# Score matmuls of two heads issued alternately in an eight-core attention stack

### What is the reference?

```python
def _mha(q, k, v):
    attn = jax.nn.softmax(jnp.einsum('bhqd,bhkd->bhqk', q, k) * SCALE, axis=-1)
    out = jnp.einsum('bhqk,bhkd->bhqd', attn, v)
    ...
for i in range(DEPTH):          # 4
    h = _ln(x, ln1_g[i], ln1_b[i])
    q, k, v = jnp.split(h @ w_qkv[i], 3, axis=-1)
    x = _mha(_heads(q), _heads(k), _heads(v)) @ w_sa_o[i] + b_sa_o[i] + x
    h = _ln(x, ln2_g[i], ln2_b[i])
    q = h @ w_q[i]
    k, v = jnp.split(context @ w_kv[i], 2, axis=-1)
    x = _mha(_heads(q), _heads(k), _heads(v)) @ w_ca_o[i] + b_ca_o[i] + x
    ...                         # feed-forward with gelu
```

### Which lines change?

A pair of scores jobs is issued as one: the even job only waits for its bank, and the odd one, which now follows it directly in TensorE's list, issues the matmuls of both heads, alternately, each into its own bank. Both heads are announced together by the last matmul. In TensorE's list all pairs of `ss` and `s` are brought together; in VectorE's, one `res.ca.0` moves ahead of `s.24`.

```diff
-LAYER_PE = ("... ss.0 ss.1 qk.6 qk.7 =sv.0.0 st.0 ss.2 st.1 ss.3 sv.1.0 =sv.0.1 ss.4 ss.5 st.2 st.3 sp.0 sp.1 ss.6 st.4 ss.7 ...
-    "s.0 s.1 q.3 k.4 s.2 t.0 s.3 k.5 s.4 t.1 t.2 v.1.4 s.5 p.0 s.6 t.3 t.4 s.7 k.6 s.8 t.5 p.1 k.7 s.9 "
-    "p.2 t.6 s.10 t.7 t.8 s.11 p.3 t.9 s.12 k.8 s.13 t.10 k.9 s.14 p.4 t.11 t.12 s.15 k.10 s.16 k.11 t.13 "
-    "s.17 p.5 t.14 s.18 t.15 p.6 t.16 s.19 s.20 p.7 t.17 s.21 k.12 s.22 t.18 k.13 p.8 s.23 t.19 k.14 k.15 "
...
+LAYER_PE = ("... ss.0 ss.1 qk.6 qk.7 =sv.0.0 st.0 st.1 ss.2 ss.3 sv.1.0 =sv.0.1 ss.4 ss.5 st.2 st.3 sp.0 sp.1 st.4 ss.6 ss.7 ...
+    "... s.0 s.1 q.3 k.4 t.0 s.2 s.3 "
+    "k.5 t.1 t.2 v.1.4 s.4 s.5 p.0 t.3 t.4 s.6 s.7 k.6 t.5 p.1 k.7 s.8 s.9 p.2 t.6 t.7 t.8 s.10 s.11 p.3 t.9 k.8 "
+    "s.12 s.13 t.10 k.9 p.4 t.11 t.12 s.14 s.15 k.10 k.11 t.13 s.16 s.17 p.5 t.14 t.15 p.6 t.16 s.18 s.19 p.7 t.17 "
+    "s.20 s.21 k.12 t.18 k.13 p.8 s.22 s.23 t.19 k.14 k.15 t.21 p.9 y.ca.0.0.8 t.20 t.22 t.23 p.10 s.24 s.25 p.11 "
+    "t.24 s.26 s.27 +v.0.0 t.25 s.28 s.29 t.26 p.12 t.27 s.30 s.31 t.28 p.13 t.29 ...
...
LAYER_DVE
-    "s.23 r.22 n.22 k.14 r.23 k.15 n.23 s.24 res.ca.0 s.25 ...
+    "s.23 r.22 n.22 k.14 r.23 k.15 n.23 res.ca.0 s.24 s.25 ...
@@ -580,11 +580,15 @@
                     for c in range(4):
                         await_emptied(pe, pj_done, PJ_USE, ("qk", l, 4 * half + c))
                     await_free(pe, sc_done, SC_USE, job)
-                    rows, tt = slice(64 * a, 64 * a + 64), slice(b * T, (b + 1) * T)
+                    if a == 0:
+                        continue
+                    tt = slice(b * T, (b + 1) * T)
                     for c in range(4):
-                        last = nc.tensor.matmul(SC[SC_USE[job][0]][0:T, c * T:(c + 1) * T], qT[rows, 4 * half + c, tt],
-                                                kT[rows, 4 * half + c, tt], start=True, stop=True)
-                    last.then_inc(ready[kind], 1)
+                        for even in (1, 0):
+                            rows, bank = slice(64 * a - 64 * even, 64 * a - 64 * even + 64), SC_USE[kind, l, s - even][0]
+                            last = nc.tensor.matmul(SC[bank][0:T, c * T:(c + 1) * T], qT[rows, 4 * half + c, tt],
+                                                    kT[rows, 4 * half + c, tt], start=True, stop=True)
+                    last.then_inc(ready[kind], 2)
                 elif kind == "st":
                     _, l, s = job
                     pe.wait_ge(probs_scaled, SCALED["ss", l, s])
@@ -671,9 +675,15 @@
                         pe.wait_ge(q_split, POOL_NTH["qs", l, hp])
                         await_emptied(pe, pj_done, PJ_USE, ("k", l, hp))
                     await_free(pe, sc_done, SC_USE, job)
-                    rows, qs, ks = slice(64 * a, 64 * a + 64), hp % Q_RING, hp % K_RING
-                    three(SC[SC_USE[job][0]][0:T, 0:SP], qzh[rows, qs, :], qzl[rows, qs, :], Kh[rows, ks, :], Kl[rows, ks, :],
-                          True, True).then_inc(ready[kind], 1)
+                    if a == 0:
+                        continue
+                    qs, ks = hp % Q_RING, hp % K_RING
+                    for n, (q, k) in enumerate(((qzh, Kh), (qzh, Kl), (qzl, Kh))):
+                        for even in (1, 0):
+                            rows, bank = slice(64 - 64 * even, 128 - 64 * even), SC_USE[kind, l, h - even][0]
+                            last = nc.tensor.matmul(SC[bank][0:T, 0:SP], q[rows, qs, :], k[rows, ks, :],
+                                                    start=n == 0, stop=n == 2)
+                    last.then_inc(ready[kind], 2)
                 elif kind == "t":
                     _, l, h = job
                     pe.wait_ge(probs_scaled, SCALED["s", l, h])
```

More of the change, by code:

```diff
@@ L87 @@
 START_POOL = "res.in.0 res.in.1 w.ca_v.0 w.ca_k.0"
-LAYER_PE = ("qk.5 qk.0 qk.1 qk.3 qk.2 qk.4 ss.0 ss.1 qk.6 qk.7 =sv.0.0 st.0 ss.2 st.1 ss.3 sv.1.0 =sv.0.1 ss.4 "
[9 rows of a table removed]
+LAYER_PE = ("qk.5 qk.0 qk.1 qk.3 qk.2 qk.4 ss.0 ss.1 qk.6 qk.7 =sv.0.0 st.0 st.1 ss.2 ss.3 sv.1.0 =sv.0.1 ss.4 ss.5 st.2 "
[9 rows of a table added]
 LAYER_ACT = ("qk.5 qk.0 qk.1 qk.3 qk.2 =w.sa_o.1 =w.sa_o.0 qk.4 ss.0 qk.6 ss.1 qk.7 st.0 w.ff_1.1 ss.2 ss.3 "
```

### What did one profiled run look like?

One profiled execution on the slowest core, in us unless ns is written; L12 is line 12 of the kernel. 1 busy time (PEld: TensorE's weight loads), 2 busy tenths in 40 slices (PEclk: granted clock), 3 DMA queues, 4 the chain that ended last, 5 costly groups with the idle time before them and its releaser, 6 DMA issues.

```text
span 748.8 us, 15442 instructions; the slowest of 8 cores (726.7 to 749.6 us)
## 1 busy us (share of the span) xinstructions
PE 656.5 (88%) x4388; PEld 531.2 (71%) x4388; DVE 440.8 (59%) x968; ACT 410.2 (55%) x1083; POOL 218.3 (29%) x241
## 2 busy tenths in 40 slices
PE   0798999989889889989979989998979989999975
PEld 0587767768777777677868867776868767776854
DVE  4448566664637756763653557675462766676455
ACT  4575556455448556553546547564545647666231
POOL 2125333250233431432031434333022344341010
PEclk9989989687989989785998599996899899999998
DMA  8333320101222330111211222021031232000000
GB/s 217 129 111 94 89 85 2 57 29 57 80 97 63 95 98 13 39 48 57 63 57 57 92 91 86 5 83 57 1 119 57 91 93 85 2 31 1 20 1 13
DMA packets 14913, 48.03 MB, mean 64 GB/s; under 512 B 1797, under 2 KB 3714, under 8 KB 14834
## 3 DMA queue, kind: packets, MB, share of 16 engines
q1 hardware_dynamic: 14834, 47.06, 20.0%
HBM read 46.82 MB, written 0.23 MB: 63 GB/s over the span
## 4 chain that ended last, share of the span: by engine, by line
PE 67%; DVE 11%; issue 9%; ACT 7%; POOL 3%; DMA 1%; DVEq 0%; ACTq 0%; POOLq 0%; SPq 0%
PE turned L502 10%; PE proj L493 9%; PE scores L493 8%; PE proj L495 7%; PE proj L494 6%; PE attn L701 6%; PE scores L495 5%; PE scores L494 5%; PE scores L585 3%; DVE probs L991 2%; ACT probs L829 2%; DVE x_normed L954 2%; DVE probs L994 2%; PE proj L510 1%; PE proj L509 1%
## 5 line engine op out<-in xcount | busy, mean ns | idle before, releaser
L461 POOL TENSOR_TENSOR w_low<-stage,w_high 128x1024 fp32r<-128x1024 f32 x50 | 118.7, 2378 | 190.8 <-ACT w_high L815 190.8
L973 DVE TENSOR_REDUCE minus_max<-scores 112x1 f32<-112x375 f32 (+1 forms) x160 | 89.1, 560 | 118.6 <-PE scores L495 70.0
L829 ACT ACTIVATE probs<-scores,minus_max 112x112 f32<-112x112 f32 (+1 forms) x258 | 118.3, 470 | 70.5 <-DVE minus_max L973 35.4
L502 PE MATMUL turned<-ident,probs 112*125 112x112 f32 (+1 forms) x518 | 98.0, 317 | 18.6 <-DVE probs L991 10.7
L815 ACT ACTIVATE probsT<-turned 125x336 f32<-125x336 f32 (+1 forms) x146 | 65.3, 461 | 82.1 <-PE turned L502 81.2
L502 PEld LDWEIGHTS turned<-ident,probs 112*125 112x125 f32 (+1 forms) x518 | 74.1, 200 | 47.7 <-issue 43.9
L991 DVE TENSOR_SCALAR probs<-probs,row_sums_inv 112x375 f32<-112x375 f32 x128 | 82.9, 652 | 8.7 <-DVE row_sums_inv L982 0.8
L815 ACT ACTIVATE w_high<-stage 128x1024 fp32r<-128x1024 f32 x78 | 81.5, 1062 | 5.5 <-PE scores L495 2.8
L493 PE MATMUL proj<-hT_high,w_high 128*128 128x224 f32 x256 | 73.6, 287 | 10.1 <-ACT kT L815 2.6
L453 POOL TENSOR_TENSOR rstd<-var_eps,minus_half 112x1 f32<-112x1 f32 x30 | 19.3, 643 | 185.6 <-DVE var_eps L951 185.6
L494 PE MATMUL proj<-hT_low,w_high 128*128 128x224 f32 x256 | 71.5, 279 | 0.0
(11 more groups left out here) (162 smaller groups left out, 1436.2 us busy)
## 6 DMA issues: line engine op xcount, KB each, us to landing
stage<-weights SPq DMA_DIRECT2D x78, 512.0 KB, 3.4
values<-weights SPq DMA_DIRECT2D x4, 512.0 KB, 10.6
out_bias<-rows SPq DMA_DIRECT2D x12, 112.0 KB, 3.8
values<-ctx_t SPq DMA_DIRECT2D x2, 376.0 KB, 6.6
qT<-weights SPq DMA_DIRECT2D x1, 512.0 KB, 13.7
kT<-weights SPq DMA_DIRECT2D x1, 512.0 KB, 14.2
X<-x SPq DMA_DIRECT2D x1, 224.0 KB, 2.6
values<-rows SPq DMA_DIRECT2D x2, 112.0 KB
```

Source lines behind the costliest of these rows:

```text
L461: nc.gpsimd.tensor_tensor(WL[:, slot_of(n), :], stages[stage_of(n)], WH[:, slot_of(n), :].bitcast(F32), ALU.subtract) \
L502: return nc.tensor.transpose(o, src, ident[0:n, 0:n])
L829: last = nc.scalar.activation(P[:, m % P_RING, c * n:c * n + n], SC[bank][0:T, c * n:c * n + n], ACT.Exp, bias=nb[:, bank, c:c + 1], scale ...
L973: nc.vector.tensor_reduce(nb[:, bank, 0:heads], SC[bank][0:T, 0:heads * n].rearrange("p (c t) -> p c t", c=heads), AX.X, ALU.min).then_inc ...
```

### How long did it take before?

| what | value |
|---|---|
| time, median of 3 (lowest to highest) | 751.21 us (740.61 to 756.88) |
| the page's profiled core | span 748.8 us |
| the 8 cores of the profiled execution | 726.7 to 749.6 us, mean granted clock 0.889 to 0.927 |
| busy share, PE / DVE / ACT / POOL | 88% / 59% / 55% / 29% |
| chain that ended last | PE 67%, DVE 11%, issue 9%, ACT 7% |
| core 3, 290 to 320 us (cross-attention): PE / DVE / ACT busy, clock | 28.83 / 21.08 / 20.92 us, 1.00 |
| core 3, 640 to 685 us (cross-attention): PE / DVE / ACT busy, clock | 43.15 / 32.77 / 27.49 us, 1.00 |
| core 3, 100 to 130 us (cross-attention): PE / DVE / ACT busy, clock | 29.78 / 11.76 / 13.47 us, 0.53 |

### Did it help?

Slower: a run takes 5.6% more time than it did.

The changed kernel takes 790.77 us (784.51 to 793.67) against 751.0 us before: 1.056 times the time, 95% interval 1.047 to 1.066. It is slower by 5.6%. The ratios in this document leave out the few executions in which one die ran at a lower clock, so that they can differ in the third digit from the quotient of two medians.

A forecast was written before the change was run, and what follows sets the result against it. TensorE was taken to bound the kernel: 51 us of its time saved, less 22 us given back at the pairs and a few more on clock, left 27 us net, for 724 us (702 to 745).

The forecast's parts named there:

- 51 us less work: TensorE's scores matmuls: 39 us saved by joining cross-attention heads plus 12 us in self-attention, together 51 us.
- A joined pair costs what one head does: Cross-attention scores on TensorE: two heads overlap in the time of one, saving 56 x 0.69 = 39 us.
- What leaves TensorE there leaves the path: At the scores, TensorE sets the time, so its 51 us saved shorten the kernel until the softmax engines hold it.
- The pair gate: At the scores, a pair needs both banks free, so starts after the second head's exp; gives back 0.35 us each, 22 us.
- worst case: At the scores, TensorE waits 1 us or more in each of 80 pairs, 80 us against 51; time near 780 us.
- A few more on clock lost after waits: On TensorE, a lower clock after waits gives back a few us more, beyond the 22 us, leaving 27 us net.

### Why was the prediction wrong?

The main cause first: the change put each pair of score jobs at the place of the odd head in TensorE's list. The even head is issued later by all that used to stand between the two, while its transposes, and the lists of VectorE and ScalarE, stay where they were. Those two engines then wait in order for scores that come later, and TensorE waits for what stands behind. TensorE's idle time rose from 92 to 164 us per core and its time at 1.2 GHz from 140 to 199 us, and that outweighs the 51 us of work saved. With the same joint, alternate issue, but the pair at the even head's place in all three lists, the kernel took 704.20 us against 749.13: a gain of 5.8% where the change lost 5.6%. That gain is not the overlap's alone: against the kernel before, 51 us less work meet 42 us more idle time, and 78 us less at 1.2 GHz, worth 39, come on top. No run has this order without the overlap.

Point by point:

- **"A joined pair costs what one head does" and 51 us less work: right.** A cross pair takes 0.70 us, as the back-to-back heads of the kernel before had shown, and a self pair 0.97 us, near the 0.94 of one group alone. The "TensorEngine Tiling (Array Packing)" page of the Trainium skill says under "Key Properties" that different tiles of the array can load and multiply in parallel; the traces agree: six matmuls in 0.70 us, against 1.21 us when both heads were put on the same half of the rows.
- **"What leaves TensorE there leaves the path": the step that failed.** It took TensorE's list as work without order. TensorE was 96% busy in that stretch with each even head's scores 6.3 us (median) ahead of its transposes, against 2.4 us at the shortest for the chain of minimum, exp, sum and division between them. The diff named every place at which an even head moves back; I read it for what it joins, not for what it delays. The time ahead fell to 4.4 us, and TensorE's waits at transposes for the division went from 16.4 to 50.2 us. Per core, waits at the cross transposes of even heads rose from 11.1 to 16.7 us and those of odd heads from 0.2 to 21.7: most of the rise is at odd heads, whose scores did not move.
- **The other engines' lists: not seen at all.** ScalarE executes its list in order. Where an exp now waits for scores that come later, finished transposes stand behind it: in one case ScalarE was idle for 4.12 us, and TensorE then waited 2.11 us at the product with the values. An odd head's division came 6.7 us after its scores (median) instead of 4.6. Moving the even heads' minimum and exp in the lists of VectorE and ScalarE to where TensorE now issues the scores brought 791 us down to 768 us, half of the loss. The rest stayed: the even heads' scores ran only 3.8 us ahead of their transposes, and 31.4 us per core were lost in waits there; another 19.5 us were lost at the transposes of odd heads. Which order in the lists causes these was not tested.
- **The pair gate (a pair may start only when both scores banks are free), 22 us, and in the worst case 80 us: about the right size, but not the main loss.** With each head issued and announced for itself in the same lists, TensorE had 18 us less idle time and the kernel took 779.45 us, 11 us less than the change, of the 40 that the change lost; with the lists of VectorE and ScalarE following TensorE's, it had 15 us less idle time and the kernel took 769.35 us against 768.33. So the joint form costs 15 to 18 us of idle time, near the forecast of 22. The worst case of 80 us, which led to 780 us, near the measured 791, is not what came about. TensorE's waits at the scores in the change are 8.4 us for an exp and 5.4 us that the profile puts down to nothing.
- **"A few more on clock lost after waits", about 5 us: the term was mis-sized.** The time at 1.2 GHz rose by 59 us per core, which costs some 29 us. The clock is also the larger part of what the better place brings: against the same issue at the odd place, with the three lists in step, it has 21 us less idle time but 101 us less at 1.2 GHz, worth 50.

The chance of 0.08 for slower was too low for a change that moves 17 jobs per layer in one of four lists that have to run in step.

### What carries over to other kernels?

In a kernel with one fixed list per engine, a job moved in one list moves the work behind it in all of them: before joining two jobs, ask which of the two places the pair takes, how far the results then run ahead of the job that uses them, and whether the other engines' lists issue in the new order. Join at the earlier place where buffers allow it; here that was worth 64 us against the later place with the lists in step. Count a wait of 2 us on TensorE as more than its length, since the clock may fall after it.

### What did the runs show of the hardware?

- **Two heads overlap without alternation.** In the kernel before, the program issued three matmuls of head 0 and then three of head 1. The timeline of TensorE there (x2: two matmuls that follow each other in time and come from one line):

```profile
95.88 0.43 PE L493 MATMUL scores<-k_high,q_high 64*112 64x376 f32 x2
96.14 0.34 PE L494 MATMUL scores<-k_low,q_high 64*112 64x376 f32 x2
96.32 0.34 PE L495 MATMUL scores<-k_high,q_low 64*112 64x376 f32 x2
```

  The fourth matmul of the program started with the first (10 ns later in the records) and ahead of the second, which started 0.26 us after the first. The page "TensorE: Matmul & The Clock Gate" of the Trainium skill says, in Part 3 under "The mechanism", that matmuls start and end in program order. Here those on different halves of the rows did not start in that order; the measurement decides. (The ends in the profile are modelled and tell nothing here.)
- **For the float32 matmuls of self-attention, which are not split into parts, it was otherwise.** Four matmuls on one half and then four on the other took 1.45 us, alternated 0.97 us, and one group of four alone 0.94. Why they overlap so little without alternation no run here tells.
- **The clock fell after waits whose longest was 2.07 us at the median** in the change (some under 1 us), and stayed low after TensorE was busy again: 6.7 us per stretch in the change (199 us in 29.6 stretches) and 9.3 us with both heads on the same half (265 us in 28.4). In the kernel before, TensorE was busy for 29.78 of the 30 us from 100 to 130 us, at a mean granted clock of 0.53. What makes it stay is open.
